# Eight chunks instead of seven, with the order of pass A, projections and mask pieces rearranged

## The edit

The chunks become 3, 4, 6, 8, 8, 8, 8, 4 tiles, so 16 in all. Eight projections instead of ten are made before pass B, three instead of five of them before the first pass A, and layer 0 makes 34 instead of 38 in all (52 in both versions over both layers). A projection in pass B is issued in two halves, with units between the halves. The units of a pair are placed after the first scores, after the products with V, between the projection halves and after them. The mask is loaded from chunk 2 on; pieces 0 to 3 are made in chunks 3 to 6 and pieces 4 to 6 in chunk 7.

```diff
 NV = NH * (HD + 1)
-TL = (4, 6, 7, 8, 8, 8, 8)
+TL = (3, 4, 6, 8, 8, 8, 8, 4)
 NCH = len(TL)
 NG = 2 * NCH
...
 HALVES = [(g, h) for g in range(NG) for h in range(-(-TL[g % NCH] * T // BANK))]
 HB = [sum(1 for g, _ in HALVES if g < n) for n in range(NG + 1)]
-AHEAD = 10
+AHEAD = 8
 MP = 7
 MC = S // MP
...
-EARLY = (0, 0, 0, 0, 4, 4, 4)
-SHIFT_AT = (1, 2, 3, 3, 3, 3)
+EARLY = (0, 0, 4, 0, 0, 4, 4, 2)
+SHIFT_AT = (1, 1, 2, 3, 3, 3, 3)
 NPAIR = sum(len(pairs(c)) for c in range(NCH))
 PAIR0 = [sum(len(pairs(n)) for n in range(c)) for c in range(NCH)]
...
     p = PAIR0[c] + i
-    if l == 0 and p < 2:
-        return [AHEAD + 2 * p, AHEAD + 2 * p + 1]
-    n = AHEAD + 2 + p + l * (NPAIR + 1)
-    return [n] if n < 2 * len(HALVES) else []
-
-
-ITEMS0 = AHEAD + 3 + NPAIR
+    n = AHEAD + 2 * HB[NCH] * l
+    if p < 2:
+        return [n + 2 * p, n + 2 * p + 1]
+    if p > NPAIR - 5:
+        return [ITEMS0 - 3 + p - (NPAIR - 2)] if l == 0 and p >= NPAIR - 2 else []
+    return [n + 2 + p] if n + 2 + p < 2 * len(HALVES) else []
+
+
+ITEMS0 = 2 * HB[NCH] + AHEAD
...
         def bank_of(n):
-            return n % 5 if n < 10 else 7
+            return (0, 1, 2, 3, 4, 7, 4, 7)[n] if n < AHEAD else 7
         def stack_landed(eng, g):
...
                                  mask[:, m * MC:(m + 1) * MC]).then_inc(raw_in[m % 2], 16)
-            restack(0, (0, 1))
+            restack(0)
             load_ctx(2)
-            restack(0, (2,))
             restack(1)
+            store_shift(0)
             load_ctx(3)
-            store_shift(0)
             restack(2)
             sp.dma_start(mats[:, 2 * D:], mats_in[:, 2 * D:]).then_inc(mats_sem, 16)
...
                 if l == 0 and c < NW:
                     sp.dma_start(w12[:, c * W0 // NW:(c + 1) * W0 // NW], f0w12[:, c * W0 // NW:(c + 1) * W0 // NW]).then_inc(w0_sem, 16)
-                if g in (4, 5):
-                    load_raw(g - 4)
-                if g == 6:
-                    for m in range(2, MP):
-                        load_raw(m)
+                if g == 2:
+                    load_raw(0)
+                    load_raw(1)
+                if g in (4, 5, 6):
+                    load_raw(g - 2)
+                if g == 7:
+                    load_raw(5)
+                    load_raw(6)
                     sp.wait_ge(mask_ready, MP)
                     sp.dma_start(masks_or_b1[:, :], b1_in).then_inc(b1_sem, 16)
                 if l and c == 3:
                     sp.dma_start(w2s, f1w2).then_inc(w2_sem, 16)
-                if l and c == 5:
-                    sp.wait_ge(s_ps, tiles_before(NCH + 5))
+                if l and c == NCH - 2:
+                    sp.wait_ge(s_ps, tiles_before(NG - 2))
                     sp.dma_start(kwords[:, SLOTS[0], 0:8, :], f1w13[:, 0:8, :]).then_inc(w1_sem, 16)
-                if l and c == 6:
-                    sp.wait_ge(s_ps, tiles_before(NCH + 6))
+                if l and c == NCH - 1:
+                    sp.wait_ge(s_ps, tiles_before(NG - 1))
                     sp.dma_start(kwords[:, SLOTS[1], 0:8, :], f1w13[:, 8:16, :]).then_inc(w1_sem, 16)
             sp.wait_ge(s_ps, 2 * NT)
...
                         if shifts:
                             shift_parts(l, c + 1)
-                        for k in share(len(at), 2, 0):
+                        for k in share(len(at), 4, 0):
                             unit(l, *at[k])
                         if shifts:
...
                         if shifts and c + 1 == NCH - 1:
                             fades(l)
-                        for k in share(len(at), 2, 1):
-                            unit(l, *at[k])
-                        if c == NCH - 1 and i == 2:
+                        for p in (1, 2, 3):
+                            for k in share(len(at), 4, p):
+                                unit(l, *at[k])
+                        if c == NCH - 1 and i == 1:
                             sum_parts()
                             if l:
                                 take_bv()
-                        if l == 0 and c == NCH - 2 and i == 3:
-                            mask_piece(0)
-                        if l == 0 and c == NCH - 1 and i < 3:
-                            mask_piece(2 * i + 1)
-                            mask_piece(2 * i + 2)
+                        if l == 0 and 3 <= c < 7 and i == 3:
+                            mask_piece(c - 3)
+                        if l == 0 and c == NCH - 1 and i == 0:
+                            mask_piece(4)
+                            mask_piece(5)
+                        if l == 0 and c == NCH - 1 and i == 1:
+                            mask_piece(6)
             def finish(f):
...
                     pe.wait_ge(k1_ready, before // 2 + 1)
-            def project(n):
+            def project(n, part=None):
+
                 q = n // 2
                 g, h = HALVES[q]
                 l = g // NCH
-                if l and h == 0:
-                    pe.wait_ge(mats_sem, 32)
                 bank = bank_of(n)
-                bank_free(n)
-                pe.wait_ge(ctx_in[g % 2], 16 * (g // 2 + 1))
+                if part != 1:
+                    if l and h == 0:
+                        pe.wait_ge(mats_sem, 32)
+                    bank_free(n)
+                    pe.wait_ge(ctx_in[g % 2], 16 * (g // 2 + 1))
+                a, b = tiles_of(q)
+                first, last = {None: (a, b), 0: (a, (a + b) // 2), 1: ((a + b) // 2, b)}[part]
                 if n % 2:
-                    a, b = tiles_of(q)
-                    for k in range(a, b):
+                    for k in range(first, last):
                         ins = nc.tensor.matmul(PS[:, bank, D * (k - a):D * (k - a + 1)], ctx_c[:, g % 2, k * T:(k + 1) * T],
                                                mat[f"wv{l}"], start=True, stop=True)
-                    ins.then_inc(v_ps, 1)
+                    if last == b:
+                        ins.then_inc(v_ps, 1)
                 else:
-                    a, b = cols_of(q)
-                    nc.tensor.matmul(PS[:, bank, 0:b - a], mat[f"wk{l}"], ctx_c[:, g % 2, a:b], start=True, stop=True).then_inc(k_ps, 1)
+                    ins = nc.tensor.matmul(PS[:, bank, D * (first - a):D * (last - a)], mat[f"wk{l}"],
+                                           ctx_c[:, g % 2, first * T:last * T], start=True, stop=True)
+                    if last == b:
+                        ins.then_inc(k_ps, 1)
             ring = []
...
                         pe.wait_ge(osb_ready, g)
+                    elif l == 0:
+
+                        pe.wait_ge(k1_ready, 4)
                     nc.tensor.matmul(PS[:, 4, 0:4 * L], zeros[:, 0:128], zeros[:, :], start=True, stop=True, skip_group_check=True)
                     pe.wait_ge(v_ready, HB[g + 1])
...
                     unit(l, 0, n)
                     if l == 0 and n % 2:
-                        project(6 + n // 2)
+                        project(4 + n // 2)
                 shift(l, 0)
...
                     pe.wait_ge(v_ones_ready, 1)
-                    pe.wait_ge(k1_ready, 5)
-                    pe.wait_ge(v_ready, 5)
+                    pe.wait_ge(k1_ready, 2)
+                    pe.wait_ge(v_ready, 2)
                 before = None
                 for c in range(NCH):
...
                                 pe.wait_ge(qstack_ready, 4 * (l + 1))
                         at = units_in(c, i)
+                        scores(l, c, lo)
                         for k in share(len(at), 4, 0):
-                            unit(l, *at[k])
-                        scores(l, c, lo)
-                        for k in share(len(at), 4, 1):
                             unit(l, *at[k])
                         if hi > lo + 1:
...
                         if c == NCH - 1 and i == 1:
                             turn_fades(l)
-                        for k in share(len(at), 4, 2):
+                        for k in share(len(at), 4, 1):
                             unit(l, *at[k])
-                        if l and c == NCH - 1 and i == 2:
+                        if l and c == NCH - 1 and i == 1:
                             spread_bv()
-                        for n in items_in(l, c, i):
-                            project(n)
+                        items = items_in(l, c, i)
+                        for n in items:
+                            project(n, 0)
+                            if n == items[0]:
+                                for k in share(len(at), 4, 2):
+                                    unit(l, *at[k])
+                            project(n, 1)
+                        if not items:
+                            for k in share(len(at), 4, 2):
+                                unit(l, *at[k])
                         for k in share(len(at), 4, 3):
                             unit(l, *at[k])
...
             transposed_norm(0)
             queries(0)
-            for n in range(1, 6):
+            for n in range(1, 4):
```

(8 more changed lines are left out.)

## What the kernel has to compute

```python
x = x + xattn0(ctx_1024, _layernorm(x), ...)       # q = ln(x) @ w_q.T; k, v = split(ctx @ w_kv.T)
x = x + self_attn0(_layernorm(x), ...)
x = x + ffn0(_layernorm(x), ...)                   # 8 experts, top 1
x = x + xattn1(_layernorm(x), ctx_1024, ctx_1024, mask, ...)
x = x + self_attn1(_layernorm(x), ...)
x = x + moe1(_layernorm(x), ...)                   # 16 experts, top 2, and 2 shared

score = jnp.einsum('bhqd,bhkd->bhqk', q, k) / jnp.sqrt(jnp.float32(dh))
score = jnp.where(mask == 0, jnp.float32(-1000000000.0), score)   # xattn1 only
attn = jax.nn.softmax(score, axis=-1)
out = jnp.einsum('bhqk,bhkd->bhqd', attn, v)
```

## Where the time went without the edit

| what | value |
|---|---|
| measured time, median of 3 | 409.75 us (409.08 to 411.23) |
| the profiled execution's own time | 411.13 us |
| span of the profiled execution | 409.3 us |
| PE (TensorE matmul) busy | 319.4 us, 78% |
| DVE (VectorE) busy | 228.3 us, 56% |
| ACT (ScalarE) busy | 167.9 us, 41% |
| chain that ended last | PE 53%, DVE 18%, issue 15%, DMA 10% |

### One profiled run, no edit

One profiled execution on the slowest core, in us unless ns is written; L12 is line 12 of the kernel. 1 busy time (PEld: TensorE's weight loads), 2 busy tenths in 40 slices (PEclk: granted clock), 3 DMA queues, 4 the chain that ended last, 5 costly groups with the idle time before them and its releaser, 6 DMA issues.

```text
span 409.3 us, 8291 instructions
## 1 busy us (share of the span) xinstructions
PE 319.4 (78%) x3356; PEld 193.1 (47%) x3380; DVE 228.3 (56%) x628; ACT 167.9 (41%) x227; POOL 61.8 (15%) x63
## 2 busy tenths in 40 slices
PE   2757987889898896157954799888999787957797
PEld 1623454556566664033440355555666455633334
DVE  2365354676767644845438547566576765334453
ACT  2443355546777686000110135554666334610220
POOL 1540131222322224000000012212222000000000
PEclk9985579989999999555785559999999999995599
DMA  5478281909293286560000108070609401910000
GB/s 156 126 194 268 78 229 21 276 24 258 64 253 101 72 221 150 156 152 0 2 0 1 53 1 207 2 207 0 143 15 288 102 2 33 381 53 1 2 0 5
DMA packets 17832, 43.96 MB, mean 107 GB/s; under 512 B 2430, under 2 KB 7422, under 8 KB 16767
## 3 DMA queue, kind: packets, MB, share of 16 engines
q1 hardware_dynamic: 17794, 43.43, 38.2%
HBM read 24.03 MB, written 0.03 MB: 59 GB/s over the span
## 4 chain that ended last, share of the span: by engine, by line
PE 53%; DVE 18%; issue 15%; DMA 10%; SPq 2%; ACT 1%; POOL 1%; POOLq 0%; DVEq 0%; ACTq 0%
PE PS L1072 11%; PE PS L1132 9%; PE PS L1114 8%; DVE row_max L650 6%; DMA qstack<-shift_rows 6%; PE PS L1111 5%; PE PS L1045 4%; PE PS L1050 4%; DMA masks_or_b<-mask_in 3%; PE PS L1323 2%; DVE masks_or_b L645 2%; PE PS L1086 2%; PE PS L1342 1%; PE PS L1013 1%; DMA ctx_c<-ctx_t 1%
## 5 line engine op out<-in xcount | busy, mean ns | idle before, releaser
L526 ACT ACTIVATE probs<-PS 128x1024 f32<-128x1024 f32 x98 | 100.0, 1024 | 103.2 <-PE PS L1114 68.0
L1072 PE MATMUL PS<-kstack,qstack 96*128 96x512 bf16 (+2 forms) x208 | 78.7, 415 | 28.9 <-DMA qstack<-shift_rows 8.7
L645 DVE CUSTOM_DVE_ANT_0 masks_or_b<-PS,mask_add,run_max 128x512 bf16<-128x512 f32 (+2 forms) x104 | 70.9, 717 | 27.3 <-PE PS L1072 26.9
L650 DVE TENSOR_REDUCE row_max<-PS 128x1 f32<-128x512 f32 (+2 forms) x104 | 64.0, 655 | 37.5 <-PE PS L1072 36.9
L1114 PEld LDWEIGHTS PS<-qstack,kstack 99*128 99x128 bf16 x784 | 55.0, 102 | 20.2 <-issue 3.7
L1114 PE MATMUL PS<-qstack,kstack 99*128 99x128 bf16 x784 | 62.7, 227 | 0.5 <-DMA qstack<-shift_rows 0.5
L1132 PE MATMUL PS<-probs,v 128*9 128x64 f32 (+1 forms) x1568 | 55.1, 282 | 0.3 <-ACT probs L526 0.3
L1072 PEld LDWEIGHTS PS<-kstack,qstack 96*128 96x128 bf16 x208 | 20.3, 103 | 71.8 <-DVE run_max L645 19.6
L450 POOL TENSOR_TENSOR kr<-kf,kparts 128x512 f32<-128x512 f32 (+2 forms) x26 | 28.6, 1101 | 150.7 <-ACT kparts L490 90.7
L1132 PEld LDWEIGHTS PS<-probs,v 128*9 128x9 f32 (+1 forms) x1568 | 36.8, 100 | 14.6 <-ACT probs L526 1.3
L1050 PE MATMUL PS<-ctx_c,mats 128*128 128x512 f32 (+2 forms) x52 | 31.6, 695 | 7.4 <-DMA ctx_c<-ctx_t 7.4
(11 more groups left out here) (190 smaller groups left out, 279.4 us busy)
## 6 DMA issues: line engine op xcount, KB each, us to landing
kstack<-kparts SPq DMA_DIRECT2D x48, 256.0 KB, 4.8
ctx_c<-ctx_t SPq DMA_DIRECT2D x8, 512.0 KB, 6.7
w<-f0w SPq DMA_DIRECT2D x4, 1024.0 KB, 5.3
kstack<-f1w SPq DMA_DIRECT2D x2, 2048.0 KB, 11.0
masks_or_b<-mask_in SPq DMA_DIRECT2D x14, 224.0 KB, 3.7
kstack<-kparts SPq DMA_DIRECT2D x12, 224.0 KB, 6.2
kstack<-kparts SPq DMA_DIRECT2D x12, 192.0 KB, 3.7
w<-f1w SPq DMA_DIRECT2D x1, 2304.0 KB, 9.7
```

The source lines that it names most:

```text
L526: nc.scalar.activation(probs[:, t % 3, :], PS[:, 2 * (t % 2):2 * (t % 2) + 2, :].rearrange("p a b -> p (a b)"), ACT.Exp, scale=SCALE).then ...
L645: nc.vector.tensor_tensor_reduce(out=masked_out[:, ring[0] % 2, 0:b - a], in0=PS[:, bank, 0:b - a], in1=mask_add[:, T0[x] * T + a:T0[x] * ...
L650: nc.vector.tensor_reduce(out=row_max[:, x, h, u:u + 1], in_=PS[:, bank, 0:b - a], axis=AX.X, op=ALU.max).then_inc(a_used, 1)
L1072: nc.tensor.matmul(PS[:, bank, 0:b - a], qstack[0:NR, 0, u, :, :].rearrange("p a b -> p (a b)"), kstack[0:NR, g % 3, u, a:b], start=True, ...
```

## Expected

TensorE was taken to bound pass B once under way, but not at its ends. Terms: mask pieces -4, spreading -7, first chunk -2, boundary +3, moved projections +2, sum -8 us: 402 us, 8 times in 10 between 391 and 412.

## On the chip

New time over old: 1.0565, so slower.

The changed kernel takes 434.85 us (median of 4 runs, 430.12 to 440.66) against 410.06 us for the kernel before in the same comparison: ratio 1.0565, 95% interval 1.047 to 1.0659. It is slower, outside the predicted range. Medians here are over all runs; ratios and intervals leave out runs more than 1.5% above the fastest of the same kernel. The profiled execution took 430.12 us.

A forecast was written before the change was run, and what follows sets the result against it.

The forecast's parts named there:

- four projections move from layer 0 to layer 1 ... plus 2: Layer 1: four projections arrive from layer 0, two in its first pairs, where the clock is low; 2 us slower.
- spreading the units, 7 us credited: Pass A units spread out: TensorE waits less for row maxima and at shifts; 4 us gained in layer 0, 3 in layer 1.
- The change does not remove tiles, units or projections: Whole kernel: amount of tiles, units and projections stays; one chunk per layer is added; no size of its own.
- Mask pieces: 4 us credited: End of layer 0: four of seven mask pieces move to earlier chunks, last chunk shorter; 4 of ten us gained.
- A shorter first pass A: 1 us per layer: Start of each layer: a first chunk of 384 columns shortens the serial first pass A; 2 us gained in all.
- One more boundary and some links: plus 3: Each layer: one more chunk boundary, 1.2 us waiting for the stored shift, and some VectorE links; 3 us slower in all.
- The other side (about 414 us): Slower case: mask wait whole, spreading half pays, start at clock 0.50 10 us longer; +4.5 us; slower by over 0.5%: 0.22.

## Afterwards

### Why the prediction was wrong

The forecast was 402 us (391 to 412), faster; the kernel took 434.85 us. **The main cause is the shortened head start of the projections.** The change makes eight projections instead of ten ahead of pass B of layer 0 and eight instead of twelve ahead for layer 1. The keys of chunks 5 and 6 (counted from 0) are then projected, split and restacked so late, in both layers, that their first pass A units wait for the restack: TensorE waited 18.7 us in four such waits. In the old kernel it had none in pass B, and one of 2.3 us in the first pass A. Two edits of the head start alone show it from both sides: taking two projections from the head start of the old kernel, with nothing else changed, made it 444.47 us (410.49 before); giving the changed kernel ten projections ahead of pass B and 36 in layer 0 made it 412.80 us (409.47 before), with all its other parts in place.

Where the time went can be read from the stored shifts, which begin the chunks. Chunks 3 and 4, the two eight-tile chunks in which the waits fall, took 23.3 and 24.7 us in layer 0 and 24.9 and 26.8 us in layer 1. In the kernel before, the eight-tile chunks that carry the same number of units took 18.9 and 17.9 us and 20.9 and 20.0 us. That is 22.1 us over both layers. With the head start put back the four take 18.8, 17.1, 22.1 and 19.9 us, 0.4 us more than before together.

Point by point:

- **The step that failed: "four projections move from layer 0 to layer 1 ... plus 2".** They were priced as TensorE time at either clock. What counts is when they are due: each pair of an eight-tile chunk makes one projection, and so a head start that is two shorter stays two shorter to the end. The keys of chunk 5 became ready for restacking 11.9 us behind the shift of chunk 3 instead of 4.2 us, and the restack and its landing take nine more. Nothing in pass B of the old profile waited there, so no row of its waits had this term; it had to be read from the diff, as the distance in pairs between a projection and its first use. In place of the 2 us the runs show the 22.1 us above.
- **A second wrong step: spreading the units, 7 us credited.** The credit was for TensorE's waits for row maxima. With the head start put back, the units wait as long for maxima as in the old kernel (4.0 us in layer 0 and 7.6 in layer 1, in both), and the shifts wait 13.4 us for VectorE (11.0 before). So nothing of the 7 us shows. Undoing the spreading and the split projections in the changed kernel cost 6.3 us (441.17 against 434.85), but its waits for keys and for the last evictions grew by more than that (by 4.2 and 4.8 us, in the longest of its runs); whether the spreading itself pays is not shown.
- **"The change does not remove tiles, units or projections"** was right: TensorE's busy time rose by 2.9 us of a 19.0 us longer span. Equal work was no guide.
- **Mask pieces: 4 us credited**, because the last transposes of layer 0 would wait less for an eviction that stands behind the mask pieces. That wait fell from 10.1 to 6.4 us, by 3.7. The agreement is partly luck: the same order of mask pieces left 4.3 us of it with the head start put back, but 10.2 us where the lead was made up in the first four pairs, and 11.2 us with the old order of units (both in the longest of those kernels' runs). The reason given for not crediting more (the last loads still queue behind a restack) held: VectorE still waited 4.33 us for one.
- **A shorter first pass A: 1 us per layer.** In layer 1, from the last step of the query preparation to the first stored shift, it took 8.6 instead of 9.7 us, as forecast. In layer 0 the first shift was stored at 26.41 instead of 27.42 us, but four projections instead of six stand ahead of that pass A; with the head start put back it was stored at 28.76 us, so there the gain is not the first chunk's.
- **One more boundary and some links: plus 3.** TensorE's waits for VectorE at the shifts (maxima and their split parts) rose from 11.0 to 12.1 us over the span, and to 13.4 us with the head start put back. About right for the boundary itself; what the shorter last chunk costs is told below.
- **The other side (about 414 us)** was seen in a slower start and a whole mask wait. Neither came: from 30 to 40 us the granted clock was 0.84 instead of 0.50. The slow side was a third thing.

The rest of the change also bought less than was forecast. Where the head start is whole, the kernel is not 8 us faster than before but the same (a twin of it, differing only in two mask loads, had a ratio of 1.0007, 0.9959 to 1.0055). Its trace says where: the first stored shift of layer 1 came 7.2 us earlier than before (217.02 against 224.22 us), and from there to the end it took 7.0 us longer (192.1 against 185.1 us). Of the gain in layer 0, 5.8 us are the shorter wait behind the mask pieces (4.3 against 10.1 us). Most of the loss in layer 1 lies in the short chunks. Its four chunks of eight tiles took 77.4 us (76.2 before), but the other 17 tiles took 66.6 us: 52.5 for the first 13 and 14.1 for the last four, counted to the last eviction. Before, the 17 tiles ahead of the eight-tile chunks took 61.0 us, and a last chunk of eight tiles took only 16.6. Part of this can be seen at the last eviction, `o_sb`. VectorE's sum over the parts of the output, `o_sum` (1.84 us from 358.94 us on), stands right ahead of it there, with the eviction at 360.98 us; in the kernel before the sum was done at 356.9 us, and the eviction at 361.44 us followed TensorE's last products at once. TensorE's waits for that eviction, with the head start put back and before:

```profile
PE PS L1219 <- DVE o_sb L705: 2.4, 1, 2.4
```

```profile
PE PS L1193 <- DVE o_sb L698: 0.5, 1, 0.5
```

In its first 13 tiles that kernel also makes two projections more than the old one. How the rest divides was not tried and stays open.

The Trainium skill, "Perfetto Trace Analysis", section "Optimization Strategy", says to take the gaps of the engine that should be busy, find the semaphore and the instruction behind each, and make that dependency start sooner. The traces agree: starting the projections of the late keys sooner cut the key waits from 18.7 to 1.2 us.

### What to carry to other kernels

When a change shortens a prefetch or reorders a software pipeline, count for every buffer the steps between where it is produced and where it is first used, before and after, beside the time that its whole way takes; an old profile shows no wait where the slack was just enough. Ask also where the lead is made. In this kernel, doubling up projections in the first four pairs removed nearly all key waits (18.7 to 3.0 us) but left the time at 421.28 us, while making them ahead of pass B and in the tail of layer 0 brought 412.80 us. From the first stored shift to that of chunk 3 the former took 11.4 us longer over both layers; it also waited longer behind the mask pieces (10.2 against 4.3 us). And the shorter last chunk left less work under which the closing sums could hide. Every piece of a change is worth its own run when the pieces act on one pipeline: here one piece lost over 20 us, and the others together came out even.

### What the runs showed of the hardware

In this kernel a wait of TensorE costs more than its own length. In the windows of the changed kernel around two of its waits for restacked keys (us; PE, PEld, DVE, ACT, POOL busy; PEclk, DMA, GB/s), the granted clock is 1.00, the 2.4 GHz level, ahead of the first wait, and 0.50, the 1.2 GHz level, in the stretches right behind both:

```profile
84.00:89.00 5.00, 4.73 (x68) 3.39 (x67) 3.92 (x8) 3.62 (x5) 2.32 (x2) 1.00 0.51 141
89.00:94.00 5.00, 0.40 (x7) 0.23 (x5) 1.52 (x7) 1.02 (x1) 0.00 (x0) 0.73 1.02 230
94.00:97.00 3.00, 3.00 (x41) 2.16 (x42) 0.97 (x2) 0.39 (x1) 0.00 (x0) 0.50 0.00 0
...
113.00:118.60 5.60, 0.00 (x0) 0.00 (x0) 0.55 (x4) 0.41 (x1) 0.00 (x0) 0.70 0.87 212
118.60:121.00 2.40, 2.34 (x30) 1.69 (x34) 0.97 (x2) 0.00 (x0) 0.00 (x0) 0.50 0.00 0
```

A group of eight score matmuls took 0.85 us behind the first wait (at 94.54 us) and 0.46 us ahead of it (at 84.07 us). This goes with the 22.1 us lost in the four chunks being more than the 18.7 us of waits in them. The Trainium skill, "TensorE: Matmul & The Clock Gate", section "HAM oscillation — how this bites in real kernels", describes the same of another kernel: TensorE waits for a DMA, its clock falls, and the next stretch starts slow; these rows agree.
